# First units of the window attention made in the gather, the set-up block taken into the sort

## What was changed

The set-up block is gone. Its loads, constants, joining of weights and turned copies are done inside the sort's block; the scaling and splitting of each layer's weights is done at the start of that layer's gather. In the sort's block the first layer's features are turned on TensorE, split in three on ScalarE and GpSimd and left on chip, so that the first gather has no loads or splits of features. In both gathers the centres of the first pair are loaded, GpSimd makes the first three units' vectors, and the copies of the first two units (spread heads, spaced points, in layer two also the doubled copies) are made; the attention block starts with those counted as done. The last two batches' window ends are finished in the attention block.

```diff
@@ sort_and_prepare @@
+            load_coords(sp, 0)          # in sync; scalar has quarters 2 and 3
+            load_coords(sp, 1)
+            for i in range(2):
+                sp.dma_start(w_lin[i][:], g["w_lin"][i]).then_inc(weights_in[i], 16)
...
+            for t in range(RT):         # gpsimd, after the weight loads
+                left = rows[:, t].rearrange("p (c f) -> p c f", c=4)
+                pool.wait_ge(high_ready, t + 1)
+                gp.tensor_tensor(left, left, part_of(by_point, 0, t), ALU.subtract).then_inc(left_ready, 1)
...
+            for t in range(RT + 1):     # scalar, after the last weights
+                if t < RT:
+                    act.wait_ge(x_turned, t + 1)
+                    nc.scalar.activation(rows[:, t].rearrange("p (c f) -> p c f", c=4), turned[t][:], ACT.Copy)
+                    nc.scalar.activation(part_of(by_point, 0, t), turned[t][:], ACT.Copy).then_inc(high_ready, 1)
...
+            for i in range(2):          # vector, after halves_ready
+                dve.wait_ge(weights_in[i], 48)
+                vec.tensor_copy(w_lin_heads[i][:, 1], close_by.rearrange("k (h f m) -> k h m f", h=HEADS, m=METHODS))
...
@@ gather_windows @@
             load_orders(0)
-            load_rows(0)
+            if layer == 1:
+                load_rows(0)
             load_orders(1)
...
                 load_orders(b)
+                if b == ORDERS:
+                    for piece in range(2 * HEADS):
+                        load_centre(sp, g, layer, centre, 0, piece, centre_in)
+            for n in range(HSLOTS):
+                sp.wait_ge(vectors_made, n + 1)
+                for h in range(HEADS):
+                    head = slice(32 * h, 32 * h + 32)
+                    sp.dma_start(by_head[head, n, h, :], vectors[head, n, :]).then_inc(heads_in, 16)
...
+            for n in range(AHEAD):      # gpsimd
+                pool.wait_ge(hot_ready, 4 * (7 + 2 * n))
+                ins = gp.tensor_tensor(vectors[:, n].rearrange("p (s c j) -> p s c j", s=STRIPS, j=WIN),
+                                       unit_rows(sorted_rows, n), unit_centres(centre, n), ALU.subtract)
...
+            link(vec.tensor_scalar(w_low[:], both[:], -1.0, None, ALU.mult))   # vector, before make_hot(0)
+            link(vec.tensor_tensor(w_scaled[:], both[:], w_low[:], ALU.max))
...
+                if b == 5:
+                    dve.wait_ge(rows_ready, 2)
+                    finish_batches(nc, g, sorted_rows, 0, 2, chain).then_inc(batches_done, 1)
+            dve.wait_ge(rows_ready, LATE)
+            finish_batches(nc, g, sorted_rows, 2, LATE, chain)
...
+                if 11 <= b < 11 + ASLOTS:      # scalar
+                    n = b - 11
+                    act.wait_ge(vectors_made, n + 1)
+                    nc.scalar.activation(spaced(g["apart_points"], n), vectors[:, n].rearrange("p (c j) -> p c j", j=WIN),
+                                         ACT.Copy)
+                    if layer == 1:
+                        for copy in range(4):
+                            double_one(act, g, n, copy, twice_in)
@@ window_attention @@
-            for n in range(AHEAD):
-                make_vectors(pool, gp, n)
...
-            vec.memset(once[:], 0.0).then_inc(closed, 2)
+            vec.memset(once[:, 0:1], 0.0).then_inc(vectors_ready, AHEAD)
+            vec.memset(once[:, 1:2], 0.0).then_inc(apart_ready, ASLOTS)
...
+            finish_batches(nc, g, sorted_rows, LATE, B, Step(dve, late_step)).then_inc(ends_ready, 1)
```

More of the change, by code:

```diff
@@ L282, in _ @@
             ins.then_inc(scales_ready, 1)
+            pe.wait_ge(turned_out, len(GROUPS))
+            for t in range(RT):
+                pe.wait_ge(normed_ready, t + 1)
+                for c in range(4):
+                    ins = nc.tensor.transpose(turned[t][:, c, :], normed[:, t, c * P:(c + 1) * P], g["ident"][:])
+                ins.then_inc(x_turned, 1)
+            for i, O in enumerate(g["O"]):
+                pe.wait_ge(conv_ready, i + 1)
+                pe.wait_ge(lin_ready, i + 1)
+                near = w_lin_heads[i][:, 1].rearrange("k h m f -> k (h m f)")
+                for heads in range(2):
+                    for part in range(2):
+                        mm(misc[i][64 * part:64 * part + 64, 64 * (heads + 1):64 * (heads + 1) + O],
+                           near[:, 64 * heads:64 * heads + 64], w_convT[i][:], start=True, stop=True, skip_group_check=True)
+                mm(misc[i][:, 192:192 + O], w_lin_heads[i][:, 0].rearrange("k h m f -> k (h m f)"), w_convT[i][:],
+                   start=True, stop=True)
+                for go in range(P // O):
+                    ins = mm(misc[i][go * O:(go + 1) * O, 448:449], w_convT[i][:], b_lin[i][:], start=True, stop=True,
+                             skip_group_check=True)
+                ins.then_inc(joined, 1)
         @block.vector
         def _(dve):
+            vec = nc.vector
+            chain = Step(dve, made)
+            link = chain.then_wait
+            chain.count = 1
+            dve.wait_ge(made, 1)
+            chain.then_wait(vec.tensor_scalar(method[:], number[:, 0:1], 3, 3, ALU.logical_shift_right, ALU.bitwise_and))
+            for m in range(2):
+                vec.tensor_scalar(g["of_method"][:, m:m + 1], method[:], float(m), None, ALU.is_equal)
+            chain.then_wait(vec.tensor_scalar(number[:], number[:], 4, 1, ALU.logical_shift_right, ALU.bitwise_and))
+            halves = [v[:].rearrange("p (r j b) -> p r j b", j=2, b=B) for v in (g["apart"], number)]
+            vec.tensor_scalar(halves[0][:, :, 0, :], halves[1][:, :, 0, :], -MASK, None, ALU.mult)
+            vec.tensor_scalar(halves[0][:, :, 1, :], halves[1][:, :, 1, :], MASK, -MASK, ALU.mult, ALU.add)
             chain = Step(dve, step)
             link = chain.then_wait
-            vec = nc.vector
             dve.wait_ge(coords_in, 192)
@@ L483, in _ @@
             load_orders(0)
-            load_rows(0)
+            if layer == 1:
+                load_rows(0)
             load_orders(1)
-            for t in range(1, RT):
-                load_rows(t)
+            if layer == 1:
+                for t in range(1, RT):
+                    load_rows(t)
             for b in range(2, B):
@@ L491, in _ @@
                 load_orders(b)
+                if b == ORDERS:
[6 more added lines that the diff above has]
+                    sp.dma_start(by_head[head, n, h, :], vectors[head, n, :]).then_inc(heads_in, 16)
+            sp.wait_ge(heads_in, 16 * HEADS * HSLOTS)
         @block.gpsimd
         def _(pool):
-            for t in range(RT):
+            for t in range(RT if layer == 1 else 0):
                 pool.wait_ge(middle_ready, t + 1)
                 nc.gpsimd.tensor_tensor(tile_part(2, t), rest[:, t], tile_part(1, t), ALU.subtract).then_inc(split_ready, 1)
+            gp = nc.gpsimd
+            gp.memset(centre[:, 2 * N:], 0.0).then_inc(tail_zeroed, 1)
+            pool.wait_ge(tail_zeroed, 1)
+            pool.wait_ge(centre_in, 16 * 2 * HEADS)
+            pool.wait_ge(batches_done, 1)
+            for n in range(AHEAD):
+                pool.wait_ge(hot_ready, 4 * (7 + 2 * n))
+                ins = gp.tensor_tensor(vectors[:, n].rearrange("p (s c j) -> p s c j", s=STRIPS, j=WIN),
+                                       unit_rows(sorted_rows, n), unit_centres(centre, n), ALU.subtract)
+                if n == 0:
+                    ins.then_inc(vectors_inner, 1)
+                    pool.wait_ge(vectors_inner, 1)
+                    ins = gp.tensor_tensor(vectors[:, n].rearrange("p (e c j) -> p e c j", e=2, j=WIN)[:, :, 0:BACK],
+                                           g["first_windows"][:, 0:2], batch_centres(centre), ALU.subtract)
+                ins.then_inc(vectors_made, 1)
         @block.vector
@@ L517, in _ @@
             vec.memset(sorted_rows[:, B * SW:], 0.0)
+            chain = Step(dve, first_step)
+            link = chain.then_wait
+            both = g["joined"][layer]
+            w_undo = g["w_undo"][layer]
+            vec.memset(ones_row[:], 1.0)
+            link(vec.tensor_scalar(w_low[:], both[:], -1.0, None, ALU.mult))
+            link(vec.tensor_tensor(w_scaled[:], both[:], w_low[:], ALU.max))
+            vec.tensor_reduce(w_top[:], w_scaled[:].rearrange("p n o -> p (n o)"), AX_X, ALU.max).then_inc(w_top_ready, 1)
@@ L518, in _ @@
+            dve.wait_ge(w_ready, 1)
+            vec.scalar_tensor_tensor(g["w_centre"][layer][:], w_halves[:, 2, 1], g["of_method"][:, 1:2], w_first[:],
+                                     ALU.mult, ALU.add)
             make_hot(0)
-            take_left(0)
+            if layer == 1:
+                take_left(0)
             make_hot(1)
-            for t in range(1, RT):
-                take_left(t)
+            if layer == 1:
+                for t in range(1, RT):
+                    take_left(t)
@@ L523, in _ @@
             for b in range(2, B):
                 make_hot(b)
```

(89 more changed lines are left out.)

372 lines of the change are left out of this document (153 added, 219 removed).

## What the kernel has to compute

```python
q = _quantize(coords)                       # three coordinates, 10 bits each
keys = [_morton_key(q), _morton_key(qt), _hilbert_key(q), _hilbert_key(qt)]
orders = [argsort(k, axis=1) for k in keys] # four orders of the 512 points
inds = [_window_inds(s) for s in orders]    # windows of K=10 neighbours
f0 = _layernorm(x).transpose(0, 2, 1)
for each layer:                             # O = 32, then 64
    allf = stack([concat(center, gathered[inds_m] - center) for m in 4 methods])
    x16 = allf[..., perm].astype(float16)   # (B*N, 10, 256), 8 heads of 32
    attn = softmax(x16 @ x16.T / sqrt(32))  # 10 x 10 for each point and head
    h = W_conv @ (attn @ x16 @ W_lin.T + b_lin)
    feats = max over window of lrelu(instance_norm(h))
```

## The kernel as it stood

| what | value |
|---|---|
| median of 3 runs | 1528.7 us (1525.79 to 1529.41) |
| profiled execution | 1524.89 us |
| its span | 1523.1 us |
| busy: PE, VectorE, ScalarE, GpSimd | 1132.6, 1017.8, 712.2, 739.3 us |
| mean granted TensorE clock | 0.872 |

### Its profile

How to read it: one execution, slowest core, us unless ns; L and a number is a source line. 1 busy time by engine, 2 the same in 40 slices (tenths; PEclk the granted TensorE clock), 3 DMA queues, 4 the chain that set the end, 5 groups by cost and what they waited for, 6 DMA issues and landing times. The chain is left out here.

```text
span 1523.1 us, 112200 instructions
## 1 busy us (share of the span) xinstructions
PE 1132.6 (74%) x50971; PEld 823.2 (54%) x50971; DVE 1017.8 (67%) x2475; ACT 712.2 (47%) x1397; POOL 739.3 (49%) x607
## 2 busy tenths in 40 slices
PE   2600195999999999469379999999999980241998
PEld 2500132667777676223268888888888870031443
DVE  6998673999999999656346666666666654454341
ACT  3810132566666666223247777677677760011230
POOL 1300102999999999110447677677777740000120
PEclk9655597999999999779579999999999995555999
DMA  4610362323222232186345555555555532412001
GB/s 139 211 31 4 82 158 41 79 73 76 72 73 72 71 74 61 35 150 101 84 108 141 137 144 140 143 142 135 145 140 141 136 92 61 162 29 56 0 1 28
DMA packets 102658, 143.38 MB, mean 94 GB/s; under 512 B 20380, under 2 KB 89624, under 8 KB 102552
## 3 DMA queue, kind: packets, MB, share of 16 engines
q1 hardware_dynamic: 92168, 119.14, 32.1%
q10 hardware_dynamic: 7856, 12.00, 3.6%
q0 software_dynamic: 2528, 11.01, 2.2%
HBM read 47.90 MB, written 7.41 MB: 36 GB/s over the span
## 5 line engine op out<-in xcount | busy, mean ns | idle before, releaser
L771 POOL TENSOR_TENSOR probs<-exps,point_inv 128x480 f32<-128x480 f32 x352 | 358.6, 1039 | 185.3 <-DVE point_inv L1028 147.3
L698 POOL TENSOR_TENSOR vectors<-sorted_rows,centre 128x960 f16<-128x960 f32 x176 | 333.6, 1896 | 12.8 <-DMA centre<-feats_scratch 12.8
L797 ACT ACTIVATE mapped<-ps_mapped 128x512 f32<-128x512 f32 x352 | 206.7, 595 | 100.0 <-PE ps_mapped L916 99.6
L948 PE MATMUL outs<-probsT,mapped 128*32 128x30 f32 x16896 | 228.8, 198 | 13.9 <-issue 12.8
L804 ACT ACTIVATE probsT<-ps_probsT 128x512 f32<-128x512 f32 x352 | 189.8, 590 | 67.5 <-PE ps_probsT L926 66.9
L1015 DVE TENSOR_REDUCE row_max<-scores 128x32 f32<-128x320 f32 x176 | 85.1, 483 | 202.7 <-PE scores L894 202.3
L948 PEld LDWEIGHTS outs<-probsT,mapped 128*32 128x32 f32 x16896 | 198.3, 110 | 39.7 <-issue 31.3
L894 PE MATMUL scores<-by_head,apart_points 128*30 128x40 f16 x16896 | 189.0, 186 | 34.5 <-DMA by_head<-vectors 29.2
L926 PE MATMUL ps_probsT<-ident,probs 128*128 128x128 f32 x1408 | 192.2, 280 | 28.0 <-issue 26.2
L894 PEld LDWEIGHTS scores<-by_head,apart_points 128*30 128x30 f16 x16896 | 164.4, 93 | 63.3 <-DMA by_head<-vectors 31.5
L926 PEld LDWEIGHTS ps_probsT<-ident,probs 128*128 128x128 f32 x1408 | 153.8, 143 | 40.2 <-issue 33.1
(11 more groups left out here) (269 smaller groups left out, 1437.4 us busy)
## 6 DMA issues: line engine op xcount, KB each, us to landing
by_head<-vectors SPq DMA_DIRECT2D x704, 60.0 KB, 2.0
twice<-vectors SPq DMA_DIRECT2D x264, 120.0 KB
ordered<-orders_scratch SPq DMA_DIRECT2D x32, 512.0 KB, 8.4
twice<-vectors ACTq DMA_DIRECT2D x88, 120.0 KB
centre<-feats_scratch SPq DMA_DIRECT2D x120, 64.0 KB
mixed<-feats_scratch SPq DMA_DIRECT2D x4, 1024.0 KB, 9.1
raw<-in_L_ffn_down_wq POOLq DMA_DIRECT2D x4, 896.0 KB, 5.1
raw<-in_L_ffn_gate_wq POOLq DMA_DIRECT2D x4, 768.0 KB, 6.9
```

The lines of the kernel that those rows point to most:

```text
L698: ins = eng.tensor_tensor(vectors[:, n % VSLOTS].rearrange("p (s c j) -> p s c j", s=STRIPS, j=WIN), rows, mids, ALU.subtract)
L771: gp.tensor_tensor(probs[:, n % 2, groups, 0:BLK].rearrange("p b (q j) -> p b q j", q=TRI), exps[:, n % 2, groups].unsqueeze(2).broadcast_ ...
L797: sc.activation(mapped[:, n % 2, k * PER_MAP:(k + 1) * PER_MAP, :], ps_mapped[k % 2][:].rearrange("p (b o) -> p b o", o=O), ACT.Copy).then ...
L948: ins = mm(outs[slot][go * O + oh * C:go * O + (oh + 1) * C, gh * DATA + e * BLK:gh * DATA + (e + 1) * BLK], mapped[:, slot, strip * SUBS ...
```

## Forecast, written ahead of the run

One chain was taken to set the time: coordinates, VectorE's sort, gather, each attention layer's first scores. Terms 14.5 + 6 + 32 - 5 = 47.5 us gave 1481 us, range 1470 to 1496.

## Timing with the edit

The kernel now needs 3.5% less time.

The changed kernel took 1475.05 us in the median (1472.26 to 1475.9), the kernel before 1528.26 us: a ratio of 0.9651, 95% interval 0.9633 to 0.9668, or 53.2 us less. The two profiled executions took 1474.81 and 1524.89 us, so their spans (1473.0 and 1523.1 us) differ by 50.1 us.

The account below looks back on a forecast made before the run.

Parts of the forecast that it names:

- Set-up: Set-up block before the sort: without its end and with coordinates first in the queues, VectorE's first reduction comes 14.5 us sooner.
- First features: First layer's gather: with features split beforehand, products need not wait from 180.26 to 186.81 us; 6 us taken.
- Start of the attention: Start of both attention layers: 16.3 and 16.6 us before first scores shrink to an estimated 3.5 each; 32 us in all.
- The further 3: Each attention layer: second scores need not wait for their spread heads either, an estimated 3 us more per layer.
- The charge of 2.5 us a layer: Both gathers: cost of the centres' load in the orders' queue, GpSimd's three units and ScalarE's copies; 5 us in all.
- The way to the other side: Inserted GpSimd and ScalarE work stretches all 32 gather batches by 1.5 us or more, returning 48 us: about 1529; given little.
- the three waits: TensorE's waits for the set-up block, first layer's gather and each attention layer's start: 14.5, 6 and 32 us.

## Review

### Why the prediction was right

The kernel became 53.2 us faster, 1475.05 us, where 1481 us was forecast, in a range of 1470 to 1496. The main cause is that the first units of each attention layer are ready when the layer begins: with that part taken out the kernel took 1502.5 us, 27.5 us more (some 2 us of it, by an estimate, because the last window ends then went back into the gather too). Putting the whole set-up block back cost 12.4 us (1487.4), splitting the first features in the gather again 9.3 us (1484.3). The three add up to 49.1 of the 53.2 us; the rest is not assigned.

- Set-up, forecast 14.5 us with VectorE's first reduction of the coordinates at about 6.3 us: right. It came at 7.05 instead of 20.87 us, and the sort ended 14.7 us earlier. The reduction had waited for a block's end and not for its data. A block with only the loads and the joining of weights put it back to 12.8 us, the whole set-up to 21.25. The weight arithmetic was free where it was moved: VectorE still waits 2.81 us for the first orders, of 7.92 us before.
- First features, forecast 6 us, because their products would start 6.55 us sooner and TensorE would meet them colder, at a lower clock: right in kind. The products started 6.9 us sooner relative to the end of the sort, and TensorE began them at the lower clock level: two batches in 7.63 us instead of 5.36. By the gather's last copied rows 4.6 us were left, against the kernel before. But the lower clock was not the change's doing, as far as the runs show: with the features turned and split in the gather again the two batches took 8.10 us, and the last rows came 6.9 us later.
- Start of the attention, forecast 13 us a layer at the first scores and 3 more for the second scores, 32 in all: the sum is right, the parts are not. The first scores came 14.7 and 15.0 us nearer to the last copied rows, because only 1.6 us passed between the end of that copy and the scores where 3.5 were estimated. The further 3 did not stay in the first layer, which gave 2.7 us back by its close (net 12.0). The second gained 20.4 net, of which 16.7 were lost again with the early units taken out; the other 3.7 us separate two kernels with the same attention code, and 2.8 of them lie in a stretch of three units that ran at granted clocks of 0.81 and 0.90. That the terms still add up to 32 is luck by those 3.7 us.
- The charge of 2.5 us a layer for work put into the gathers was the mis-sized term: 1.3 us at most instead of 5. Between the first and the last copied rows both gathers took 53.5 us with that work, as in the kernel before without it, a batch every 3.76 us. VectorE's four one-hot indicators of a batch, 2.74 us, took 3.49 to 4.48 us beside a unit's vectors; its wait of 1.02 us per batch, and the second buffer where that was not enough, took it up:

```profile
195.48 3.49 DVE L687 TENSOR_SCALAR hot<-ordered,point 128x2048 bf16<-128x2048 f16 x4 [1.02 <-PE products L756]
```

In the second gather VectorE once awaited a load of orders that was issued behind the centres' eight issues, for 2.23 us, and this too left the pace of the copied rows as it was. Ahead of its first copied rows the second gather took 1.3 us longer than before, 0.8 of it two batches of products (7.11 us instead of 6.36, at granted clocks of 0.75 and 0.84); whether the inserted work has a part in that is not shown. The late load:

```profile
649.81 2.74 DVE L687 TENSOR_SCALAR hot<-ordered,point 128x2048 bf16<-128x2048 f16 x4 [2.23 <-DMA ordered<-orders_scratch]
```

- The way to the other side, every gather batch stretched by 1.5 us, did not occur: copied rows came every 3.76 us through both gathers.

Against the 50.1 us by which the two profiles differ, the sum of 47.5 us was 2.6 us short: the charge made 3.7 us of that, set-up and attention 0.6, while the first features gave 1.4 less than forecast and 0.3 us were lost in stretches that the prediction left out. The medians differ by 3.1 us more, since the profiled execution of the kernel before was 3.4 us below its median. That the forecast came within 6 us thus rests on the three waits, and on errors that partly cancel.

### What to carry to other kernels

Look at what released the first instruction behind each wait: where it is a block's end or a chain load, make, copy, and the engines had slack in the stage ahead, moving that chain into the earlier stage is worth nearly the whole wait (here 14.7 of 16.9 us and 15.0 of 17.2), once for each time the stage begins. Charge work placed into an engine's regular wait at nothing as long as the wait and the buffers behind it can take it up. Before a difference of a few microseconds is put down to a change, read the granted clock of the stretch in both profiles: the first two batches of the second gather's products, the same work each time, took 5.36 to 7.90 us in eight profiles here.

### What the runs showed of the hardware

Small copies of VectorE became slow where they met an instruction of GpSimd: the copy of 128x10 elements took 1.35 us and ended at 230.59, 0.03 us after GpSimd's clearing (228.76 to 230.56), while one of 128x15 took 0.17 us in the kernel before with GpSimd idle. With the copies moved to the layer's unit 8 it took 0.93 us and ended at 267.33, again 0.03 us after an instruction of GpSimd (267.30). The Trainium skill, "SBUF — State Buffer", section "SBUF: two separate sides", says that GpSimd and some instructions of VectorE, those in a two-port mode among them, share a port pair that the first to start keeps for a whole instruction while the other waits; the end times in the trace agree with that. That these copies ran in such a mode no run shows.

TensorE's second scores of the second layer were cut by a gap of 1.83 us that no wait explains, in the trace's words by "issue":

```profile
701.45 1.03 PE L1141 MATMUL scores<-by_head,apart_points 128*30 128x40 f16 x87 [1.83 <-issue]
```

Such gaps, 0.7 to 2.1 us each, stand in the first units of that layer (seven between 697.8 and 726 us); later in the layer they are shorter, 0.33 us at 738.5 and at 749.6 us. The seven stand 123 to 128 matmuls apart, each matmul with its weight load, whatever the matmuls compute, and six of 0.4 to 2.6 us in the kernel before stand 124 to 128 apart: they go by the count of instructions and not by a unit's work. What makes them was not tested.
